# A two-layer decoder: the banded attention's scores of two groups of heads issued as one block on two halves of the TensorE array

## The chip, the cores and the metric

The kernel is one program on one core of a Trainium2 chip. Its time is device microseconds from the first to the last instruction; what is compared is the median of several executions. The engines that matter here are TensorE (PE in the profile; its weight loads stand apart as PEld), VectorE (DVE) and ScalarE (ACT), each with its own queue, worked through in order and tied together by semaphores.

## The reference, cut to the stage that changes

The program is a decoder of six steps on 8 sequences of 256 tokens with 512 features. The fourth, a local ("banded") attention with 32 heads of 16 features, is the one that changes:

```
x = x + _L1_attn_ref(_layernorm(x), qkv_w, proj_w, proj_b)
    q, k, v = (x @ qkv_w.T) as 32 heads of 16
    attn = einsum('bhnd,bhmd->bhnm', q, k) * scale
    m = _local_mask(8, N)               # (w - |i-j|/2)/w for i-8 <= j < i+8, else 0
    attn = softmax(where(m != 0, attn * m, -inf))
    out = einsum('bhnm,bhmd->bhnd', attn, v) @ proj_w.T + proj_b
```

## The kernel before, in words

The sequences are worked through one batch after the other, 8 batches; in this stage a software pipeline runs over them (`Banded.over`: two steps unrolled, a loop over batches 1 to 5, and three more unrolled). Each pass of it, `step(i)`, has 8 sub-steps u = 0 to 7, one for each group g of four heads.

Since a token sees only 16 neighbours, queries are cut into 8 blocks of 32, and each block meets a window of 48 keys. `QBD` holds the queries block-diagonally: for group g and block b a matrix whose columns are 4 heads x 32 queries, and whose rows are the 128 features of eight heads. Of these 128 rows only the 64 of the group's own four heads hold anything but zeros: even groups have theirs in rows 0 to 63, odd groups in rows 64 to 127. `QBD` is cleared once beforehand, and ScalarE then writes the q projections into it (L1228, eight activations for each of the four projections q0 to q3; qn serves groups 2n and 2n+1). `bKT` holds the keys in the same row order.

`scores(i, g)` (L1111 to L1119) fills one PSUM bank, `g % 2`: first a bf16 matmul against the identity that puts a large negative number where a key lies outside the band (L1116, 384 columns), then for each of the 8 blocks an fp32 matmul of 128 rows, 48 columns (L1118). The trace shows each fp32 matmul as two weight loads and two matmuls. Before it the engine waits on `scores_done`: VectorE has to have read the bank's last contents.

Then, per group: VectorE multiplies by the band's factors and so empties the bank (L1263), takes the maximum and subtracts it (L1266, L1267); ScalarE takes the exponential (L1210); two sub-steps after its scores TensorE turns the probabilities (`turn_probs`, L1129, 4 transposes) and ScalarE copies them out (L1214); three sub-steps after, TensorE multiplies by the values (`values`, L1140) and VectorE takes the heads' own blocks, divided by the sums (L1280).

Between these lie the projections, in two further PSUM banks that pass through two cyclic lists, A (k2, k3, x1, k0, k1, turn1, v0, v1) and B (q3, x0, q0, q1, turn0, proj0, proj1, q2): an item may only be started when the item before it in its own list has been copied out. TensorE's order in one pass is, by sub-step: 0: scores, k2, turn_probs, values, q3; 1: scores, k3, turn_probs, values, x0, x1; 2: scores, q0, turn_probs, values, k0; 3: scores, q1, turn_probs, values, k1; 4: turn0 and turn1 (L1167), scores, proj0, turn_probs, values; 5: scores, v0, turn_probs, values; 6: scores, proj1, turn_probs, values; 7: scores, v1, turn_probs, values, q2. All projections are recorded at L688 (`pe_project`), x at L694. ScalarE copies out the q items, x and turn; VectorE the k, v and proj items.

The first stage, a causal attention, has a matmul that bears on this one: L738 multiplies four heads of 32 rows each, issued one after the other, each on its own 32 rows of the array and into its own bank; between L722 (128 rows) ahead of it and L743 (128 rows) behind it.

Of the kernel before, what the change touches and what calls it, by code (L numbers as in the profile page):

```python
# [30 lines left out]
BLK = 32  # L31
NBLK = T // BLK
WIDE = BLK + 2 * WIN
# [331 lines left out]
def decoder(nc, x_in, ctx_t, w_qkv0, w_o0, decay, first, w_ffn, w_qkv1, w_p1, b_p1, w_q, b_q, w_kv,  # L365
            b_k, b_v, w_p, b_p, w_gate, w0, w1, wo, consts_in, out):
    rows_dram = nc.dram_tensor("sorted_rows", (SLOT_TILES * P, ROW), F32).ap()
    with ExitStack() as ctx:
# [3 lines left out]
        def sem(name):  # L372
            return ctx.enter_context(nc.semaphore(name))

        ps = ctx.enter_context(nc.psum_tensor("ps", [P, 8, 512], F32))
# [16 lines left out]
        def area(t, start, *dims, dt=F32, parts=P):  # L392

            n = int(np.prod(dims))
            words = n // 2 if dt == BF16 else n
            ap = t[0:parts, start:start + words]
            if dt != F32:
                ap = ap.bitcast(dt)
            if len(dims) == 2:
                ap = ap.rearrange("p (a b) -> p a b", b=dims[1])  # L400
            if len(dims) == 3:
                ap = ap.rearrange("p (a b c) -> p a b c", b=dims[1], c=dims[2])
            return ap
# [39 lines left out]
        QBD = area(W, 0, KT_D * 2 * NBLK, 4, BLK)  # L443
        bOn = area(W, 8192, NBLK, NH1 // 4, DH1)
        bOT = area(W, 9216, 4, T)
        bKT = area(scr, 2048, KT_D, T + 2 * WIN)
# [72 lines left out]
        r = {n: sem(f"route_{n}") for n in (  # L519
            "stats_ready", "rstd_ready", "xn_ready", "first_logits", "logits_full", "kept", "logits_ready",  # L520
            "mask_ready", "counts_full", "plan_ready", "gate_in", "gate_exp", "scattered", "gate_w")}
# [164 lines left out]
        def pe_project(pe, o, w, x):  # L686
            for k in range(KT_D):
                last = pe.matmul(o, w(k), x(k), start=(k == 0), stop=(k == KT_D - 1))  # L688
            return last

        def pe_turn(pe, o, src, by):

            for k in range(KT_D):
                last = pe.transpose(o[:, k * P:(k + 1) * P], src[:, k * P:(k + 1) * P], by)  # L694
            return last
# [399 lines left out]
        def pe_banded(pe):  # L1095
            st = banded

            def taken(i, kind, n):
                pe.wait_ge(st.free[st.bank(kind, n)], st.use(i, kind, n) + 1)

            def fill(i, kind, n):

                use = st.use(i, kind, n)
                if not (isinstance(use, int) and use == 0):
                    pe.wait_ge(st.free[st.bank(kind, n)], use)
                return ps[:, WORK + st.bank(kind, n), :]

            def done(kind, n, last):
                last.then_inc(st.full[st.bank(kind, n)], 1)

            def scores(i, g):  # L1111
                j, half = divmod(g, 2)
                if not (isinstance(i, int) and i == 0 and g < 2):
                    pe.wait_ge(st.scores_done, i * 8 + (g - 1))
                o = ps[:, g % 2, 0:NBLK * WIDE]
                pe.matmul(o, ident_b, outside, start=True, stop=False)  # L1116
                for b in range(NBLK):
                    last = pe.matmul(o[:, b * WIDE:(b + 1) * WIDE],  # L1118
                                     QBD[:, g * NBLK + b, :, :].rearrange("p h q -> p (h q)"),  # L1119
                                     bKT[:, j, BLK * b:BLK * b + WIDE], start=False, stop=b == NBLK - 1)  # L1120
                last.then_inc(st.scores_full, 1)

            def turn_probs(i, g):

                pe.wait_ge(st.probs_ready, i * 8 + (g + 1))
                if not (isinstance(i, int) and i == 0 and g < 2):
                    pe.wait_ge(st.turned_done, i * 8 + (g - 1))
                for m in range(KT_D):
                    last = pe.transpose(ps[:, 2 + g % 2, m * P:(m + 1) * P],  # L1129
                                        PB[g % 2][:, 2 * m:2 * m + 2, :].rearrange("p b k -> p (b k)"), ident)  # L1130
                last.then_inc(st.turned_full, 1)

            def values(i, g):
                pe.wait_ge(st.turned_done, i * 8 + (g + 1))
                if g % 4 == 0:
                    pe.wait_ge(st.v_rows[g // 4], i * (16 * st.PARTS) + 16 * st.PARTS)
                if not (isinstance(i, int) and i == 0 and g < 2):
                    pe.wait_ge(st.pv_done, i * 8 + (g - 1))
                for m in range(KT_D):
                    last = pe.matmul(ps[:, 6 + g % 2, m * P:(m + 1) * P], PTB[g % 2][:, m, :],  # L1140
                                     VW[:, m * 8 + g, :, :].rearrange("p r c -> p (r c)"), start=True, stop=True)
                last.then_inc(st.pv_full, 1)

            def work(i, kind, n):
                if not st.has(i, kind, n):
                    return
                if kind == "q" and n == 0:
                    taken(i, "x", 1)
                if kind == "proj":
                    taken(i, "turn", n)  # L1150
                if kind == "x":
                    pe.wait_ge(st.xn_ready, i * TT + (n + 3))
                o = fill(i, kind, n)
                c = slice(n * P, (n + 1) * P)
                if kind == "x":
                    last = pe_turn(pe, o, xn[:, n, :], ident)
                elif kind == "q":
                    last = pe_project(pe, o[:, 0:T], lambda k: Wqkv1[:, k, c], lambda k: xnT[:, k, :])
                elif kind == "k":
                    last = pe_project(pe, o[:, 0:T], lambda k: Wqkv1[:, k, D + n * P:D + (n + 1) * P], lambda k: xnT[:, k, :])  # L1160
                elif kind == "v":
                    last = pe_project(pe, o, lambda k: xnT[:, k, c], lambda k: Wqkv1[:, k, 2 * D:3 * D])
                elif kind == "turn":
                    if n == 0:
                        pe.wait_ge(st.pv_done, i * 8)
                    for b in range(4):
                        last = pe.transpose(o[:, b * P:(b + 1) * P],  # L1167
                                            bOn[:, 4 * n + b, :, :].rearrange("p g d -> p (g d)"), ident)
                elif kind == "proj":
                    last = pe_project(pe, o, lambda k: bOT[:, k, c], lambda k: Wp1[:, k, :])  # L1170
                done(kind, n, last)

            first = {0: [("k", 2)], 1: [("k", 3)], 2: [("q", 0)], 3: [("q", 1)], 4: [("proj", 0)], 5: [("v", 0)],
                     6: [("proj", 1)], 7: [("v", 1)]}
            second = {0: [("q", 3)], 1: [("x", 0), ("x", 1)], 2: [("k", 0)], 3: [("k", 1)], 7: [("q", 2)]}

            def step(i):
                now, behind = st.has(i, "S"), st.has(i, "turn")
                for u in range(8):
                    if u == 4:  # L1180
                        work(i, "turn", 0)
                        work(i, "turn", 1)
                    if now:
                        scores(i, u)
                    for item in first[u]:
                        work(i, *item)
                    if u < 2 and behind:
                        turn_probs(i - 1, 6 + u)
                    if u >= 2 and now:
                        turn_probs(i, u - 2)  # L1190
                    if u < 3 and behind:
                        values(i - 1, 5 + u)
                    if u >= 3 and now:
                        values(i, u - 3)
                    for item in second.get(u, ()):
                        work(i, *item)

            pe.wait_ge(zero_keys, 1)
            st.over(pe, step)

        def act_banded(act):
# [760 lines left out]
        ident_b = area(scr, 15296, P, dt=BF16)  # L1962
        outside = area(scr, 15024, NBLK * WIDE, dt=BF16)
# [799 lines left out]
```

## Time and profile before

| | us |
|---|---|
| three executions: median (lowest to highest) | 2407.05 (2402.83 to 2426.67) |
| the profiled execution | 2413.1 |
| its span from first to last instruction | 2411.3 |
| TensorE busy in the span | 2106.9 |
| VectorE busy in the span | 1729.7 |
| ScalarE busy in the span | 1183.4 |
| banded stage with scores on TensorE, from first to last L1118 | 705.5 to 1131.0 |

The views used are the page of the whole execution; the chain of work that ended last; sums of waits; busy time by stretch; groups of instructions by line; and the timeline, in which neighbouring instructions of one line are merged into one row: start, length, engine, line, operation, tiles, shape, count, and in brackets the idle time before it and what ended that. Matmuls overlap in the pipeline, so the start of one row and the start of the next say how long a piece held the engine; the lengths overlap.

### The profile page before, as it was taken

The page shows a single profiled execution, that of the slowest core. Times are in us where ns is not written, and L with a number is a line of the kernel's source. Part 1 is how long each engine was busy: PE and PEld are TensorE (multiplying, and loading weights), DVE is VectorE, ACT ScalarE, POOL GpSimd, SP SyncE. Part 2 cuts the span into 40 slices and gives each one's busy share as a digit, 9 for nine tenths or more (in the row PEclk, how much of TensorE's full clock was granted, in tenths as well). Part 3 has the DMA queues.
Part 4 walks back from the last instruction along what each step waited for, and adds up shares of the span by engine and source line. Part 5 has one row for each costly group of instructions (what it writes and reads, how often), then busy time and mean ns, then how long its engine had stood idle before and what let it go on. Part 6 is the DMA issues. An engine that isn't in the chain of part 4 may idle for free.

```text
span 2411.3 us, 36353 instructions
## 1 busy us (share of the span) xinstructions
PE 2106.9 (87%) x11945; PEld 1673.4 (69%) x11960; DVE 1729.7 (72%) x2715; ACT 1183.4 (49%) x2150; POOL 687.1 (28%) x892
## 2 busy tenths in 40 slices
PE   6999999852799999999489999960899999999997
PEld 4776767641368777777267888850788888888885
DVE  4577777787846666666357776421899999999996
ACT  2444444423544333333233434311788888888884
POOL 1022222115520000000221221005145465465553
PEclk9999999965999999999799999655999999999998
DMA  5000000004200000000443334046124233143110
GB/s 224 1 1 9 9 9 9 10 9 180 105 13 13 13 13 13 13 14 13 64 99 85 78 87 85 2 179 244 37 78 180 71 138 145 43 150 135 43 48 5
DMA packets 85466, 160.68 MB, mean 67 GB/s; under 512 B 39482, under 2 KB 64314, under 8 KB 81152
## 3 DMA queue, kind: packets, MB, share of 16 engines
q1 hardware_dynamic: 68448, 113.75, 15.4%
q0 software_dynamic: 11312, 35.55, 4.1%
q10 hardware_dynamic: 5616, 10.23, 1.5%
q8 instruction: 51, 0.84, 0.1%
q14 instruction: 39, 0.32, 0.0%
HBM read 98.51 MB, written 33.18 MB: 55 GB/s over the span
## 4 chain that ended last, share of the span: by engine, by line
PE 76%; DVE 10%; POOL 4%; ACT 3%; issue 3%; DMA 2%; SPq 1%; DVEq 0%; ACTq 0%; POOLq 0%; PEldq 0%; another core or an unknown queue 0%
PE ps L688 23%; PE ps L2406 9%; PE ps L2408 9%; PE ps L2407 9%; PE ps L1429 5%; PE ps L1118 4%; PE ps L763 3%; PE ps L1140 2%; PE ps L694 1%; PE ps L2401 1%; PE ps L1413 1%; PE ps L1441 1%; POOL sorted_rows L2290 1%; PE ps L722 1%; PE ps L1129 1%
## 5 line engine op out<-in xcount | busy, mean ns | idle before, releaser
L2520 DVE TENSOR_TENSOR ring<-W,ring 128x1024 fp32r<-128x1024 f32 x390 | 468.2, 1248 | 30.3 <-ACT ring_last L2480 19.3
L2480 ACT CAST ring<-W 128x1024 fp32r x390 | 397.4, 1052 | 123.6 <-PE ps L2408 114.8
L688 PE MATMUL ps<-scr,W 128*128 128x256 f32 (+1 forms) x1408 | 331.3, 379 | 10.1 <-DVEq L1777 2.0
L688 PEld LDWEIGHTS ps<-scr,W 128*128 128x128 f32 (+1 forms) x1408 | 245.3, 184 | 44.3 <-issue 3.5
L688 PE MATMUL ps<-W,scr 128*128 128x512 f32 x512 | 253.8, 642 | 8.3 <-DVEq L1777 4.8
L2406 PE MATMUL ps<-ring,rows_turned 128*128 128x512 f32 x546 | 216.8, 397 | 6.4 <-DVE ring L2520 6.4
L2408 PE MATMUL ps<-ring,rows_turned 128*128 128x512 f32 x546 | 214.1, 392 | 0.0
L2407 PE MATMUL ps<-ring,rows_turned 128*128 128x512 f32 x546 | 214.0, 392 | 0.0
L2564 POOL TENSOR_SCALAR scr<-scr,cst 128x512 f32<-128x512 f32 x38 | 139.7, 3675 | 193.3 <-ACT scr L2463 193.1
L688 PEld LDWEIGHTS ps<-W,scr 128*128 128x128 f32 x512 | 99.8, 205 | 115.6 <-issue 104.2
L555 POOL TENSOR_TENSOR small<-small 128x2 f32<-128x2 f32 x120 | 30.8, 257 | 494.1 <-DVE small L548 487.7
L841 ACT ACTIVATE scr<-ps,small 128x128 f32<-128x128 f32 (+1 forms) x256 | 104.3, 419 | 120.2 <-DVE small L891 120.2
L1214 ACT COPY scr<-ps 128x512 f32<-128x512 f32 x64 | 37.5, 586 | 219.6 <-PE ps L1129 219.6
L1118 PEld LDWEIGHTS ps<-scr,W 128*128 128x128 f32 x1024 | 122.6, 192 | 3.3
L2406 PEld LDWEIGHTS ps<-ring,rows_turned 128*128 128x128 f32 x546 | 103.1, 189 | 27.7 <-issue 7.0
L1429 PE MATMUL ps<-W 128*128 128x33 f32 x768 | 120.4, 290 | 0.0
L1118 PE MATMUL ps<-scr,W 128*128 128x48 f32 x1024 | 120.4, 271 | 0.0
L2408 PEld LDWEIGHTS ps<-ring,rows_turned 128*128 128x128 f32 x546 | 103.1, 189 | 21.7
L2407 PEld LDWEIGHTS ps<-ring,rows_turned 128*128 128x128 f32 x546 | 103.2, 189 | 20.7
L1228 ACT ACTIVATE W<-ps,cst 128x256 f32<-128x256 f32 x256 | 96.9, 493 | 37.0 <-PE ps L688 37.0
L1429 PEld LDWEIGHTS ps<-W 128*128 128x128 f32 x768 | 112.4, 214 | 0.6 <-ACT W L1626 0.3
L2566 POOL TENSOR_TENSOR cst<-cst,scr 128x512 f32<-128x512 f32 x38 | 107.6, 2832 | 8.1 <-DMA cst<-out_x,cst 5.2
(304 smaller groups left out, 4563.9 us busy)
## 6 DMA issues: line engine op xcount, KB each, us to landing
W<-in_w SPq DMA_DIRECT2D x16, 2048.0 KB, 12.5
W<-in_wo SPq DMA_DIRECT2D x8, 2048.0 KB, 18.0
sorted_rows<-scr POOLq DMA_DIRECT2D x1, 10062.0 KB, 44.5
rowb<-sorted_rows ACTq DMA_DIRECT2D x39, 256.0 KB, 2.7
query_rows<-q_high SPq DMA_DIRECT2D x64, 128.0 KB, 3.0
key_rows<-k_high SPq DMA_DIRECT2D x64, 128.0 KB, 3.2
W<-in_w_qkv SPq DMA_DIRECT2D x2, 3072.0 KB, 11.7
W<-in_ctx_t SPq DMA_DIRECT2D x8, 512.0 KB, 3.6
```

What stands on the lines that cost most here:

```text
L688: last = pe.matmul(o, w(k), x(k), start=(k == 0), stop=(k == KT_D - 1))
L841: last = act.activation(PR[:, u % 2, h, 0:nk], scores_at(st, u)[:, h, :], ACT.Exp, bias=negmax[:, u % 2, h:h + 1], accum_out=rsum[:, t, 4 ...
L1118: last = pe.matmul(o[:, b * WIDE:(b + 1) * WIDE], QBD[:, g * NBLK + b, :, :].rearrange("p h q -> p (h q)"), bKT[:, j, BLK * b:BLK * b + WI ...
L1228: last = act.activation(QBD[:, (2 * n + h // 4) * NBLK:(2 * n + h // 4 + 1) * NBLK, h % 4, :], o[:, 0:T].rearrange("p (b q) -> p b q", b=N ...
L1429: last = pe.matmul(ps[:, 6 + j // 2, c:c + DH0 + 1], cPT[:, k, 4 * j + h, t * P:(t + 1) * P], cV[par][k][:, 4 * j + h, :], start=(k == 0), ...
L2406: pe.matmul(o, x[0], w[0], start=start, stop=False)
L2407: pe.matmul(o, x[1], w[0], start=False, stop=False)
L2408: return pe.matmul(o, x[0], w[1], start=False, stop=stop)
L2480: act.copy(ring[slot][:, 0, :], chunk_of_weights(off[c >= UPS], c)).then_inc(ex["chunk_high"], 1)
L2520: dve.tensor_tensor(ring[slot][:, 1, :], chunk_of_weights(off[c >= UPS], c), ring[slot][:, 0, :].bitcast(F32), ALU.subtract).then_inc(ex[" ...
L2564: ch.done(pool.tensor_scalar(YS, YS, gate_of[:, i:i + 1], None, ALU.mult))
L2566: ch.done(pool.tensor_tensor(XR, XR, YS, ALU.add))
```

## The change

`scores` takes a pair of groups, j, and is issued at u = 0, 2, 4 and 6 instead of at every u. It waits until VectorE has emptied both banks (`scores_done` at 2j of the batch rather than one less than g), issues both masks, and then for each block the matmul of the even group and that of the odd one. These now take 64 rows instead of 128: rows 0 to 63 of `QBD` and `bKT` for the even group, into bank 0, and rows 64 to 127 for the odd group, into bank 1. The rows left out held zeros in `QBD`, so the sums are the same. Each group's last matmul still raises `scores_full`. Nothing changes on the other engines but the numbers of lines below.

```diff
-            def scores(i, g):
-                j, half = divmod(g, 2)
-                if not (isinstance(i, int) and i == 0 and g < 2):
-                    pe.wait_ge(st.scores_done, i * 8 + (g - 1))
-                o = ps[:, g % 2, 0:NBLK * WIDE]
-                pe.matmul(o, ident_b, outside, start=True, stop=False)
+            def scores(i, j):
+
+                if not (isinstance(i, int) and i == 0 and j == 0):
+                    pe.wait_ge(st.scores_done, i * 8 + 2 * j)
+                for half in range(2):
+                    pe.matmul(ps[:, half, 0:NBLK * WIDE], ident_b, outside, start=True, stop=False)
                 for b in range(NBLK):
-                    last = pe.matmul(o[:, b * WIDE:(b + 1) * WIDE],
-                                     QBD[:, g * NBLK + b, :, :].rearrange("p h q -> p (h q)"),
-                                     bKT[:, j, BLK * b:BLK * b + WIDE], start=False, stop=b == NBLK - 1)
-                last.then_inc(st.scores_full, 1)
+                    for half in range(2):
+                        r = slice(64 * half, 64 * half + 64)
+                        last = pe.matmul(ps[:, half, b * WIDE:(b + 1) * WIDE],
+                                         QBD[r, (2 * j + half) * NBLK + b, :, :].rearrange("p h q -> p (h q)"),
+                                         bKT[r, j, BLK * b:BLK * b + WIDE], start=False, stop=b == NBLK - 1)
+                        if b == NBLK - 1:
+                            last.then_inc(st.scores_full, 1)
...
-                    if now:
-                        scores(i, u)
+                    if now and u % 2 == 0:
+                        scores(i, u // 2)
```

On TensorE the loop's pass begins, before the change, with one group's mask (L1116) and its eight fp32 matmuls (L1118), then k2 (L688):

```order
L1116 MATMUL ps<-scr 128x384 [waits banded_scores_done]
L1118 MATMUL ps<-scr,W 128x48 x8
L1105 REGISTER_ALU
L688 MATMUL ps<-scr,W 128x256 [waits banded_work0_free]
L688 MATMUL ps<-scr,W 128x256 x3
```

After it, the same place reads (L1120 is the line of the fp32 matmuls now):

```order
L1116 MATMUL ps<-scr 128x384 [waits banded_scores_done]
L1116 MATMUL ps<-scr 128x384
L1120 MATMUL ps<-scr,W 128x48 x16
L1105 REGISTER_ALU
L688 MATMUL ps<-scr,W 128x256 [waits banded_work0_free]
L688 MATMUL ps<-scr,W 128x256 x3
```

Two masks and sixteen fp32 matmuls stand together, behind one wait.

At u = 2 and 3 TensorE has, before the change, q0, turn_probs (L1129), values (L1140), k0, then the scores of group 3, then q1 (`banded_work1_free` is list B, `banded_work0_free` list A):

```order
L688 MATMUL ps<-scr,W 128x256 [waits banded_work1_free]
L688 MATMUL ps<-scr,W 128x256 x3
L1129 MATMUL ps<-cst,scr 128x128 [waits banded_turned_done,banded_probs_ready]
L1129 MATMUL ps<-cst,scr 128x128 x3
L1140 MATMUL ps<-scr 128x128 [waits banded_pv_done,banded_turned_done]
L1140 MATMUL ps<-scr 128x128 x3
L688 MATMUL ps<-scr,W 128x256 [waits banded_work0_free]
L688 MATMUL ps<-scr,W 128x256 x3
L1116 MATMUL ps<-scr 128x384 [waits banded_scores_done]
L1118 MATMUL ps<-scr,W 128x48 x8
L688 MATMUL ps<-scr,W 128x256 [waits banded_work1_free]
```

After the change, the same place (L1132 and L1143 are the old L1129 and L1140):

```order
L688 MATMUL ps<-scr,W 128x256 [waits banded_work1_free]
L688 MATMUL ps<-scr,W 128x256 x3
L1130 REGISTER_ALU [waits banded_probs_ready]
L1132 MATMUL ps<-cst,scr 128x128 [waits banded_turned_done]
L1132 MATMUL ps<-cst,scr 128x128 x3
L1143 MATMUL ps<-scr 128x128 [waits banded_pv_done,banded_turned_done]
L1143 MATMUL ps<-scr 128x128 x3
L688 MATMUL ps<-scr,W 128x256 [waits banded_work0_free]
L688 MATMUL ps<-scr,W 128x256 x3
L688 MATMUL ps<-scr,W 128x256 [waits banded_work1_free]
```

The scores of group 3 have moved ahead of q0, and k0 and q1 are neighbours. In the same way k3 follows q3 directly between u = 0 and 1.

## Rows read from the trace of the kernel before

**Rows 1.** The page's head and busy times.

```profile
span 2411.3 us, 36353 instructions
...
PE 2106.9 (87%) x11945; PEld 1673.4 (69%) x11960; DVE 1729.7 (72%) x2715; ACT 1183.4 (49%) x2150; POOL 687.1 (28%) x892
```

**Rows 2.** The chain of work that ended last, shares of the span.

```profile
PE 76%; DVE 10%; POOL 4%; ACT 3%; issue 3%; DMA 2%; SPq 1%; DVEq 0%; ACTq 0%; POOLq 0%; PEldq 0%; another core or an unknown queue 0%
```

**Rows 3.** TensorE's waits, 760 to 1130 us: total us, times, longest.

```profile
PE ps L1167 <- ACT W L1228: 8.4, 6, 1.4
```

**Rows 4.** Busy time by stretch, summed over 760 to 1140 us.

```profile
sum 380.00, PE 368.53 PEld 301.55 DVE 239.23 ACT 142.75 POOL 26.31; mean PE 46.07 PEld 37.69 DVE 29.90 ACT 17.84 POOL 3.29
```

**Rows 5.** Groups by line: count, busy us, mean ns, idle us before.

```profile
L1118 PE MATMUL ps<-scr,W 128*128 128x48 f32 x1024 | 120.4, 271 | 0.0
```

**Rows 6.** Timeline of TensorE in batch 4, from q3 to turn0.

```profile
927.03 1.89 PE L688 MATMUL ps<-scr,W 128*128 128x256 f32 x8
928.76 0.33 PE L1116 MATMUL ps<-scr 128*128 128x384 bf16 x1
928.92 1.88 PE L1118 MATMUL ps<-scr,W 128*128 128x48 f32 x16
930.64 1.96 PE L688 MATMUL ps<-scr,W 128*128 128x256 f32 x8
932.43 0.60 PE L1129 MATMUL ps<-cst,scr 128*128 128x128 f32 x4
...
933.76 1.04 PE L694 MATMUL ps<-cst,scr 128*128 128x128 f32 x8
...
936.52 1.96 PE L688 MATMUL ps<-scr,W 128*128 128x256 f32 x8
938.31 0.60 PE L1129 MATMUL ps<-cst,scr 128*128 128x128 f32 x4
...
939.64 1.89 PE L688 MATMUL ps<-scr,W 128*128 128x256 f32 x8
941.37 0.33 PE L1116 MATMUL ps<-scr 128*128 128x384 bf16 x1
...
943.25 1.96 PE L688 MATMUL ps<-scr,W 128*128 128x256 f32 x8
...
949.67 1.09 PE L1167 MATMUL ps<-cst,W 128*128 128x128 f32 x8 [1.40 <-ACT W L1228]
```

**Rows 7.** Timeline of ScalarE in the same stretch.

```profile
928.96 3.03 ACT L1228 ACTIVATE W<-ps,cst 128x256 f32<-128x256 f32 x8 [1.61 <-PE ps L688]
...
938.95 0.59 ACT L1214 COPY scr<-ps 128x512 f32<-128x512 f32 x1 [3.48 <-PE ps L1129]
...
939.86 3.02 ACT L1228 ACTIVATE W<-ps,cst 128x256 f32<-128x256 f32 x8
```

**Rows 8.** Timeline around one L738, first stage (narrow windows split rows).

```profile
200.07 0.27 PE L722 MATMUL ps<-cst,scr 128*128 128x128 f32 x1
...
200.27 0.31 PEld L738 LDWEIGHTS ps<-W,scr 32*128 32x128 f32 x8 [0.17 <-issue]
...
200.38 0.20 PEld L738 LDWEIGHTS ps<-W,scr 32*128 32x128 f32 x4
...
200.60 0.24 PE L740 MATMUL ps<-scr 3*128 3x128 bf16 x4
...
200.76 0.23 PEld L743 LDWEIGHTS ps<-scr 128*128 128x128 bf16 x4 [0.16 <-issue]
```

**Rows 9.** Timeline of TensorE in the first and the last batch.

```profile
724.06 1.99 PE L688 MATMUL ps<-scr,W 128*128 128x256 f32 x8 [0.41 <-ACT W L1228]
...
750.57 0.33 PE L1116 MATMUL ps<-scr 128*128 128x384 bf16 x1
...
1093.48 0.33 PE L1116 MATMUL ps<-scr 128*128 128x384 bf16 x1
...
1135.22 1.13 PE L1140 MATMUL ps<-scr 128*128 128x128 f32 x8 [0.80 <-DVE W L1280]
```

**Rows 10.** Timeline of VectorE: group 5's bank is emptied.

```profile
960.77 0.56 DVE L1263 TENSOR_TENSOR scr<-ps,cst 128x384 f32<-128x384 f32 x1
```

## The prediction

> **What bounds the kernel now.** First the page: TensorE is busy 2106.9 of 2411.3 us [rows 1], and 76% of the chain that ended last is its work [rows 2]. That is an average over six stages, so the banded stage is read by itself: from 760 to 1140 us TensorE is busy 368.5 of 380 us, VectorE 239 and ScalarE 143 [rows 4]. TensorE's only named wait there is 8.4 us, in 6 waits of 1.4 us, for ScalarE's query copies ahead of turn0 [rows 3]. So TensorE bounds this stage, and what it is spared counts until another engine is too late. Where that is, the timeline has to say: for each piece of TensorE work, how long before it the buffer it needs came free.
>
> A batch takes (1093.48 - 750.57) / 6 = 57.15 us [rows 9]. In it one group's scores hold TensorE from one mask to what follows, 928.76 to 930.64 = 1.88 us: 0.16 for the mask, 1.72 for the 16 loads and matmuls of L1118, 107 ns each [rows 6]. A matmul of 48 columns streams far less than one of 256, yet 8 of those at q3 take 927.03 to 928.76 = 1.73 us, 216 ns each [rows 6]; by columns 48 would need 216 x 48/256 = 40 ns. So at L1118 it is not the streaming that takes 107 ns but the load of 128 columns of fp32 weights, and there are 1024 such loads [rows 5].
>
> **What the change saves on TensorE.** Count and columns of the loads stay; they cost less only if loads for the upper and the lower half of the rows run at the same time. The trace has no case with two halves. The nearest has four quarters, L738: its 8 loads start from 200.27 on, the second four from 200.38 on, and the next line's matmuls start at 200.60 [rows 8]. So four loads share one load time, 0.11 us, and eight take two. Bounds for two halves: nothing shared, 16 x 0.107 a group as now; or all shared in twos, half of it. I take the second, since L738 is the same form of code (fp32, neighbouring calls on different rows and banks), so a pair's 32 loads take 1.72 instead of 3.44 us: 1.72 saved.
>
> Against it stands the passage between whole and split array. The last whole-array matmul ahead of L738 starts at 200.07 and streams 0.11; the first load of L738 starts at 200.27, 0.09 after that; and this load, 0.11, is not hidden behind a running matmul, as it is in an unbroken stream: 0.20 us in. Out: L740 starts at 200.60 with 128 columns of bf16 (about 0.05 and three starts of 7 ns), the next whole-array load at 200.76, again 0.09 after, and again an open load of 0.11: 0.20 [rows 8]. Each pair of scores has one way in (behind the masks) and one out: 0.40. Both masks stay, 0.33 the pair. The bounds are 0 (all hidden) and 0.40; I take 0.40, as the rows show.
>
> A pair: 2 x 1.88 = 3.76 now, 0.33 + 0.20 + 1.72 + 0.20 = 2.45 then; saved 1.3. Four pairs a batch: 5.3 us.
>
> The Trainium skill ("TensorE: Matmul & The Clock Gate", section on the 56 ns gap) says that with hardware decoding off the sequencer spends about 62 ns on each matmul, which would speak against shared loads: they want a matmul every 54 ns. By that figure a pair's 32 matmuls would take 1.98 instead of 1.72, an estimate that costs about 1 us a batch and would give some 7 us less gain. At L738 eight loads and eight matmuls passed in 0.33 us, 41 ns a pair [rows 8], which does not bear the rule out, though eight is a short run.
>
> **What the moved scores uncover.** The scores of an odd group did not only take TensorE's time, they stood between an item and the next of its PSUM list, and covered the copy. Each such place, with row times of batch 4:
>
> q0 to q1 (list B, copied by ScalarE). turn_probs starts at 938.31, ScalarE's copy of it at 938.95, then the exponential, then q0's eight activations from 939.86 to 942.88 [rows 7]. That chain hangs on turn_probs: it ends 4.57 after it. TensorE finished k0 at 941.37, then did group 3's scores, and began q1 at 943.25 [rows 6], 0.37 after the copies. Without these scores it stands at 941.37 and waits for 942.88 plus 0.06 (the same reaction as at L1167): a new wait of 1.57 us. Queued behind it are q1, turn_probs, values and k1, and so all of sub-step 3.
>
> q3 to x0 (list B). q3's activations run 928.96 to 931.99 [rows 7], 4.96 after q3's start. x0 begins at 933.76 [rows 6]; without group 1's scores TensorE would be there at 931.88. New wait 0.17.
>
> q1 to turn0: no scores of an odd group lie between q1's matmuls and L1167; the wait of 1.40 [rows 6] stays. q2 to q3 and x1 to q0 have a pair of scores between them, 2.45 instead of 1.88: more cover. The k and v items are copied by VectorE, which has a third of its time free [rows 4].
>
> The wait on `scores_done` now asks for both banks. The tightest place is the pair 6/7: it needs group 5's bank emptied. VectorE did that from 960.77 to 961.33 [rows 10], after the two groups of values of sub-step 4; counted from proj0's end, which both hang on, TensorE would be at the pair at 962.1. Slack 0.8 us, so I cost it at nothing; if VectorE is later than that, all of TensorE waits, and behind it VectorE's own scores. At the pair 2/3 group 1's bank is emptied some 3.5 us early.
>
> So a batch in the steady run gains 5.3 - 1.57 - 0.17 = 3.54 us.
>
> **The sum.** Six batches (1 to 6): 21.2 us. Batch 0 has no values between q3 and x0, so there the cover for q3's copies is thinner: a wait of about 1.46; and q1 waits already, 0.41 us [rows 9], so that the 1.88 us taken from in front of it give nothing: 5.3 - 1.46 - 1.88 + 0.17 (a small wait for VectorE that goes) = 2.1. In batch 7 most projections are gone and TensorE waits for VectorE's own blocks at its end [rows 9]; VectorE's 4.5 us a group then set the time, and only the start of the pair helps: 0.5. Sum 23.8 us. The stages do not overlap (each waits for the last x of the one before), so this goes straight to the end. Against the profiled execution: 2413.1 - 23.8 = 2389.3, a ratio of 0.990. That execution lies 6 us over the median; on the median 2407.05 it is 2383.
>
> **The rivals.**
> Loads of the two halves don't overlap. Then the pair costs 0.4 more than now, 1.6 a batch, and the waits of 1.74 come all the same: 3.3 x 6 = 20, with batch 0 (1.6 + 3.2) and batch 7 (1) about 26 us slower: 2433. It speaks for it that no row shows halves of 64 rows; against it L738. It decides from the load's mean spacing: above about 85 ns the change is a loss. Chance 0.11.
> The loads overlap only in part: an fp32 matmul is two loads into the same rows, and if the second holds up the other half's first, four loads take three load times. Then a pair saves 0.86 - 0.4 = 0.46, 1.84 a batch, and the waits eat it: 2407, no change. L738 shows four first loads ahead of four second ones, so it is unlikely: 0.07.
> VectorE becomes late for the joint wait. The own blocks of two groups and the statistics of the next layer norm lie close ahead of the odd groups' multiply. 1 to 2 us a batch: 2390 to 2398. 0.12.
> The passages cost less, as the open loads are partly hidden behind the mask or the drain is shorter with 64 rows: up to 1.6 a batch, so 2371. 0.08.
> The forecast, 2377 to 2389 with pitch and waits each off by a little: 0.62.
>
> **How the numbers follow.** The forecast gives 2383. The range leaves out the first rival and the outer half of the fourth and of the second: 2372 to 2404. Differences of about 1%, 24 us, can be told from no change here; the forecast lies just at that border. Faster by over 1%: half of the forecast's cases and the fourth rival, 0.40; within 1%: the other half, the third and the second, 0.49; slower: the first, 0.11.
>
> **What would show it.** In the profile after: a pair's block from mask to the next L688 of 2.4 to 2.5 us (4.2 if loads don't overlap); idle time of about 0.17 us ahead of the first split load and the first whole one; a wait of TensorE on L1228's copies (the line shifts by three) of about 1.6 us at q1 and 0.2 at x0 in each batch, beside the 1.4 at turn0, some 3.1 us a batch in sum against 1.4 now; a batch of 53.6 us. The forecast is wrong if TensorE waits on VectorE's multiply ahead of the masks, or if the spacing of the 32 loads is not near 54 ns.

## The result, and the profile after

The changed kernel takes 2389.75 us in the median of 7 executions (2385.8 to 2399.73) against 2415.12 (2402.83 to 2426.67) of the kernel before; the ratio is 0.9908, 95% interval 0.9882 to 0.9935. Two later series of executions (a2 and a3 below) gave 0.9898 (0.9855 to 0.9940) and 0.9896 (0.9869 to 0.9923). The profiled execution took 2399.73 us.

The page's head, busy times and chain, to be read against [rows 1, 2]:

```profile
span 2397.9 us, 36353 instructions
...
PE 2076.3 (87%) x11945; PEld 1623.6 (68%) x11960; DVE 1731.7 (72%) x2715; ACT 1183.4 (49%) x2150; POOL 688.5 (29%) x892
...
PE 73%; DVE 11%; ACT 5%; POOL 4%; issue 4%; DMA 2%; SPq 1%; DVEq 0%; ACTq 0%; POOLq 0%; PEldq 0%; another core or an unknown queue 0%
```

As many instructions as before, on TensorE too. TensorE is busy 30.6 us less, and the time in which at least one weight load runs is down by 50 us. Its share of the chain is down from 76% to 73%, and ScalarE's is up from 3% to 5%: part of the time that TensorE was spared it now spends waiting for ScalarE. The sums of TensorE's waits from 760 to 1110 us say where (L1231 is the old L1228, the copies of q; L1170 the old L1167, turn0), against [rows 3]:

```profile
PE ps L1170 <- ACT W L1231: 8.4, 6, 1.4
PE ps L688 <- ACT W L1231: 8.4, 6, 1.4
...
PE ps L1116 <- DVEq L1268: 0.6, 1, 0.6
```

The wait at turn0 is as it was; the second row is new, six times 1.4 us at q1. The timeline of TensorE, from k0 of batch 3 (883.51) over its turn0 and the pair behind it to the first pair of batch 4 and the last batch, shows both waits and the pair of scores, against [rows 6] (start, length, what, count, idle before it):

```profile
883.51 1.89 PE L688 MATMUL ps<-scr,W 128*128 128x256 f32 x8
886.80 1.99 PE L688 MATMUL ps<-scr,W 128*128 128x256 f32 x8 [1.40 <-ACT W L1231]
...
893.25 1.09 PE L1170 MATMUL ps<-cst,W 128*128 128x128 f32 x8 [1.40 <-ACT W L1231]
894.18 0.49 PE L1116 MATMUL ps<-scr 128*128 128x384 bf16 x2
894.60 1.99 PE L1120 MATMUL ps<-scr,W 64*128 64x48 f32 x32
896.52 3.70 PE L688 MATMUL ps<-W 128*128 128x512 f32 x8
...
919.85 0.49 PE L1116 MATMUL ps<-scr 128*128 128x384 bf16 x2
...
928.80 0.60 PE L1132 MATMUL ps<-cst,scr 128*128 128x128 f32 x4
...
930.36 1.09 PE L694 MATMUL ps<-cst,scr 128*128 128x128 f32 x8
...
1079.74 0.49 PE L1116 MATMUL ps<-scr 128*128 128x384 bf16 x2
...
1108.24 0.50 PE L1116 MATMUL ps<-scr 128*128 128x384 bf16 x2 [0.65 <-DVEq L1268]
...
1125.79 1.06 PE L1170 MATMUL ps<-cst,W 128*128 128x128 f32 x8 [1.37 <-DVE W L1283]
```

A pair holds TensorE from 894.18 to 896.52 = 2.34 us, where two single groups took 3.76. Its 32 fp32 loads and matmuls stand in 896.52 - 894.60 = 1.92 us. The row of its loads gives their spacing (a single one of them lasts 0.19 us):

```profile
894.60 1.86 PEld L1120 LDWEIGHTS ps<-scr,W 64*128 64x128 f32 x32 [0.32 <-issue]
```

From the first start to the last there are 1.86 - 0.19 = 1.67 us for 31 steps, 54 ns a load. That makes 1.72 us for 32, and leaves 0.20 for the way out. k0, begun at 883.51, takes 1.73, and q1 does not follow until 886.80. A batch takes (1079.74 - 919.85) / 3 = 53.30 us against 57.15. (The last two rows are used with e8 below.)

The stage, from its first mask to the first turn0 behind the last batch, was 1139.77 - 705.45 = 434.3 us and is 411.5, 22.9 less. The spans of the two profiled executions differ by only 13.4 us, mainly since the first stage took longer in this one: its L763 matmuls (count, shortest, median and longest in ns, first and last start) end here 7.4 us later than at 512.5 before,

```profile
L763 PE MATMUL ps<-scr x768: 192/276/402, 51.9 to 519.9; 128*128 128x32 f32 x192
```

and in the second profile of the same kernel (run a2 below) they end as before:

```profile
L763 PE MATMUL ps<-scr x768: 192/276/402, 49.9 to 512.9; 128*128 128x32 f32 x192
```

So a difference of two profiled executions can't be read as the change's effect to better than some 7 us; the stage's own length and the medians can.

### The profile page after: what moved, and what is told of

Read it like the earlier page. It is cut to its first block, busy times and chain, and to the rows that moved or that the text cites. A ratio compares the mean times of both kernels' runs of the same rounds, so it can differ in the third digit from the quotient of the medians.

```text
span 2397.9 us, 36353 instructions
## 1 busy us (share of the span) xinstructions
PE 2076.3 (87%) x11945; PEld 1623.6 (68%) x11960; DVE 1731.7 (72%) x2715; ACT 1183.4 (49%) x2150; POOL 688.5 (29%) x892
## 4 chain that ended last, share of the span: by engine, by line
PE 73%; DVE 11%; ACT 5%; POOL 4%; issue 4%; DMA 2%; SPq 1%; DVEq 0%; ACTq 0%; POOLq 0%; PEldq 0%; another core or an unknown queue 0%
PE ps L688 22%; PE ps L2409 9%; PE ps L2411 9%; PE ps L2410 9%; PE ps L1432 5%; PE ps L763 3%; PE ps L1120 2%; ACT W L1231 2%; PE ps L694 1%; PE ps L2404 1%; PE ps L1416 1%; PE ps L1444 1%; POOL sorted_rows L2293 1%; PE ps L1143 1%; PE ps L722 1%
## 5 line engine op out<-in xcount | busy, mean ns | idle before, releaser
L688 PE MATMUL ps<-scr,W 128*128 128x256 f32 (+1 forms) x1408 | 332.9, 381 | 21.2 <-ACT W L1231 12.1
L688 PEld LDWEIGHTS ps<-scr,W 128*128 128x128 f32 (+1 forms) x1408 | 247.1, 185 | 60.2 <-ACT W L1231 15.3
L688 PE MATMUL ps<-W,scr 128*128 128x512 f32 x512 | 258.0, 651 | 8.5 <-DVEq L1780 4.8
L688 PEld LDWEIGHTS ps<-W,scr 128*128 128x128 f32 x512 | 102.0, 210 | 118.7 <-issue 107.1
L1231 ACT ACTIVATE W<-ps,cst 128x256 f32<-128x256 f32 x256 | 96.8, 492 | 32.4 <-PE ps L688 32.4
L763 PEld LDWEIGHTS ps<-scr 128*128 128x128 f32 x768 | 100.1, 204 | 8.9 <-issue 5.7
L763 PE MATMUL ps<-scr 128*128 128x32 f32 x768 | 99.0, 282 | 3.4 <-DVE scr L940 3.2
```

The costliest lines, as they stand in the source:

```text
L763: last = pe.matmul(ps[:, OB, c], PT[k][:, u % 2, h, :], V[:, k, c], start=(k == 0), stop=(k == len(st.blocks(t)) - 1))
L1231: last = act.activation(QBD[:, (2 * n + h // 4) * NBLK:(2 * n + h // 4 + 1) * NBLK, h % 4, :], o[:, 0:T].rearrange("p (b q) -> p b q", b=N ...
```

## The experiments

Ratios are to the kernel before, run beside them. They answer four questions: is it the shared loads that gain (e1, e2, e3, e6), what does the moved order cost (e1, e7), is there more to gain in the waits on the query copies (e4, e5, e8), and does it repeat (a2, a3).

### e1: the new order without the split

```diff
-                                         QBD[r, (2 * j + half) * NBLK + b, :, :].rearrange("p h q -> p (h q)"),
-                                         bKT[r, j, BLK * b:BLK * b + WIDE], ...
+                                         QBD[:, (2 * j + half) * NBLK + b, :, :].rearrange("p h q -> p (h q)"),
+                                         bKT[:, j, BLK * b:BLK * b + WIDE], ...
```

> The changed kernel with its order of work (pairs of groups, two banks, every second sub-step) but with all 128 rows in each fp32 matmul, so without the split of the array. My theory (the gain is the shared loads, the moved order only costs): a pair holds TensorE for 3.76 us as two single groups do, the new wait at q1 stays at about 1.4 us a batch and the one at x0 at about 0.2, so batches 1 to 6 lose about 1.6 us each and batch 0 three to five: 13 to 15 us slower than before, ratio 1.005 to 1.007. Rival (the order itself is part of the gain, for example because VectorE gets two groups at once): at or below 1.000.

Measured: 2444.58 us, ratio 1.0129 (1.0094 to 1.0164). The direction is that of my theory, the size twice it (31 us for 13 to 15). The timeline of TensorE, one batch apart and with the piece behind a pair:

```profile
849.22 1.10 PE L1170 MATMUL ps<-cst,W 128*128 128x128 f32 x8 [1.40 <-ACT W L1231]
850.15 0.49 PE L1116 MATMUL ps<-scr 128*128 128x384 bf16 x2
850.48 3.67 PE L1120 MATMUL ps<-scr,W 128*128 128x48 f32 x32
853.98 5.36 PE L688 MATMUL ps<-W 128*128 128x512 f32 x8
859.18 0.60 PE L1132 MATMUL ps<-cst,scr 128*128 128x128 f32 x4
...
880.43 0.49 PE L1116 MATMUL ps<-scr 128*128 128x384 bf16 x2
...
939.54 0.49 PE L1116 MATMUL ps<-scr 128*128 128x384 bf16 x2
```

A pair on 128 rows takes 853.98 - 850.15 = 3.83 us: moving two groups together shares nothing by itself. The batch from 880.43 to 939.54 takes 59.11, 1.96 more than 57.15, which is the new waits (1.6) and 0.07 a pair. But four of the batches 1 to 6 take 60.8, and the last batch, with pairs of 3.83 us too, takes 1172.98 - 1120.30 = 52.7 from its first mask to turn0, where the kernel before takes 1139.77 - 1093.48 = 46.3: 6 us that the expectation had put at nothing. For the 60.8 the rows above say why: the eight matmuls of proj0, 3.5 us everywhere else, take 853.98 to 859.18 = 5.2. The granted clock (the column behind the engines' busy times) was down there, by the view of stretches:

```profile
855.00:859.00 4.00, 4.00 (x8) 1.67 (x7) 0.78 (x2) 0.00 (x0) 0.00 (x0) 0.70 0.00 0
```

0.70 over four microseconds is a time at 1.2 GHz and the rest at 2.4. Ahead of it TensorE had waited 1.4 us, done turn0 and turn1 (0.93 us), and then had a pair of 3.8 us, little but loads with 48 columns behind each. Whether the wait is needed for the fall e1 doesn't tell; e7 does.

### e2: the split without pairs

The kernel before with each group's fp32 matmuls on its own 64 rows:

```diff
+                    r = slice(64 * half, 64 * half + 64)
                     last = pe.matmul(o[:, b * WIDE:(b + 1) * WIDE],
-                                     QBD[:, g * NBLK + b, :, :].rearrange("p h q -> p (h q)"),
-                                     bKT[:, j, BLK * b:BLK * b + WIDE], ...
+                                     QBD[r, g * NBLK + b, :, :].rearrange("p h q -> p (h q)"),
+                                     bKT[r, j, BLK * b:BLK * b + WIDE], ...
```

> The kernel before, in its old order, with the fp32 matmuls of each single group cut to the group's own 64 rows: the loads of only one half are in a row, so nothing is there to share them with. My theory: the load of 64 rows costs the same 107 to 112 ns as that of 128, and each of the 64 groups pays a passage into the split array and out of it, 0.33 us as measured at the pairs of the changed kernel: about 18 to 21 us slower than before, ratio 1.007 to 1.009, a group's block 2.2 us against 1.88. Rival (a load of fewer rows is cheaper by itself, and that is the gain): a block of 1.3 to 1.6 us and a ratio of 0.99 or less.

Measured: 2434.92 us, ratio 1.0078 (1.0052 to 1.0103). One group in the timeline:

```profile
815.87 0.33 PE L1116 MATMUL ps<-scr 128*128 128x384 bf16 x1
816.12 1.98 PE L1119 MATMUL ps<-scr,W 64*128 64x48 f32 x16
818.03 1.99 PE L688 MATMUL ps<-scr,W 128*128 128x256 f32 x8
```

2.16 us against 1.88. A load of 64 rows is no cheaper than one of 128, and the passage into the split array and out of it costs 0.28 a group. The rival falls. The stage's batches lay at 59.7 and 63.0 us in turn. In the three longer ones the clock was down as well: the group of scores behind turn0, 845.72 to 848.83 in one of them, took 3.11 us instead of 2.16, so here it fell within a single group of 2.2 us, not behind a run of 3.8.

### e3: the halves one behind the other

```diff
-                for b in range(NBLK):
-                    for half in range(2):
+                for half in range(2):
+                    for b in range(NBLK):
```

> The changed kernel with the two loops of a pair exchanged: all eight blocks of the even group, then all eight of the odd one, still on 64 rows each and in the same places of the order. If loads are shared only between neighbours in the queue (my theory): nothing overlaps but at the seam, the 32 loads take 3.4 us, a pair 4.0 instead of 2.34, and the kernel is slower than before by the passages and the new waits, 0.3 x 4 + 1.6 = 2.8 us a batch, some 22 to 28 us in all, ratio 1.009 to 1.012. Rival (TensorE's queue looks far enough ahead to run the two halves side by side whatever their order): pairs of 2.3 us and the changed kernel's ratio of 0.991.

Measured: 2465.11 us, ratio 1.0189 (1.0141 to 1.0236). A pair in the timeline:

```profile
895.68 0.49 PE L1116 MATMUL ps<-scr 128*128 128x384 bf16 x2
896.10 3.36 PE L1120 MATMUL ps<-scr,W 64*128 64x48 f32 x32
899.40 3.60 PE L688 MATMUL ps<-scr,W 128*128 128x256 f32 x8
902.79 0.72 PE L1132 MATMUL ps<-cst,scr 128*128 128x128 f32 x4
```

The same instructions as in the changed kernel, in another order: 32 loads in 3.30 us instead of 1.92, a pair in 3.72. What is shared is the seam: the loads of one half start 112 ns apart, and the odd half's first starts at 897.48, with three of the even half's sixteen still to come, so that its first four run beside the even half's last. So the sharing needs both halves' loads close together in the queue. The expected pair of 4.0 was a little high, the expected total (22 to 28 us) too low against 51, and the clock has a part in it: from 899.40 eight matmuls of 256 columns take 3.39 us, where 1.8 is usual, at a granted clock of 0.66 in this stretch:

```profile
899.00:904.00 5.00, 5.00 (x23) 4.13 (x23) 1.87 (x5) 0.45 (x1) 0.28 (x1) 0.66 0.19 38
```

### e6: alternating in twos

```diff
-                for b in range(NBLK):
-                    for half in range(2):
+                for n in range(2 * NBLK):
+                    for half in ((n // 2) % 2,):
+                        b = 2 * (n // 4) + n % 2
```

> The changed kernel with a coarser alternation: two blocks of the even group, two of the odd one, and so on (runs e3 showed that eight and eight share no load). Each fp32 matmul is two loads, so four loads into one half stand ahead of each load of the other. If the queue lets only the next load pass (the loads of neighbours are shared at the seams alone): 32 loads in 16 runs of loads with 7 seams of one shared load each, about 2.7 us for the loads of a pair against 1.72, and with the waits of 1.4 us the time is near that of the kernel before, ratio 0.998 to 1.004. If the queue looks further ahead than four loads: pairs of 2.34 us and 0.990.

Measured: 2399.3 us, ratio 0.9929 (0.9901 to 0.9957).

```profile
889.26 0.49 PE L1116 MATMUL ps<-scr 128*128 128x384 bf16 x2
889.68 2.02 PE L1121 MATMUL ps<-scr,W 64*128 64x48 f32 x32
891.63 3.70 PE L688 MATMUL ps<-W 128*128 128x512 f32 x8
```

By the ratios e6 is 5 to 8 us behind the changed kernel. In the profile the stage takes 1125.56 - 709.00 = 416.6 us, some 5 longer: 1 is the pairs, and 4 lie in the last batch, where one pair took 4.37 us at the lower clock (see e8).

### e4, e5, e8: the copies of q0 and q1 first

On ScalarE, at sub-steps 2 and 3, before `turned` and `probs`:

```diff
+                    if u in (2, 3):
+                        work(i, "q", u - 2)
...
                     for item in items.get(u, ()):
-                        work(i, *item)
+                        if u not in (2, 3):
+                            work(i, *item)
```

e4 and e8 are this on the changed kernel, e5 on the kernel before.

> The changed kernel with one move on ScalarE: at sub-steps 2 and 3 the eight copies of q0 and q1 are made first, ahead of the copy of the turned probabilities and the exponential, instead of behind them. My theory says that the gain left open lies in the two waits of 1.4 us on these copies, at q1 and at turn0: from q0's end TensorE has turn_probs, values and k0 to do, 3.06 us, and the copies would end 3.2 us after it. Both waits fall to about 0.2: 2.4 us a batch for batches 1 to 6, and in batch 0 the wait of 2.29 us and with it the 1.6 us of lower granted clock go. 17 to 19 us faster than the changed kernel, ratio to the kernel before about 0.983. Rival 1 (the wait only moves: values and turn_probs now wait for ScalarE's late copy and exponential): 0.989 to 0.991. Rival 2 (VectorE bounds a batch of less than 53 us): 0.987.

> The kernel before with the same move on ScalarE and nothing else. Here only the wait at turn0 is open (1.4 us, batches 1 to 6), since group 3's scores cover q0's copies: 1.2 us a batch, 7 to 8 us in all, ratio 0.997. If this kernel gains as much as the move gains on the changed kernel (0.992), the move is worth the same without the pairs, and the wait at q1 is not what the pairs uncovered; by my theory it gains less than half of that.

> The changed kernel with the copies first, a second time, since its gain over the changed kernel (11 us) was less than the 17 to 19 us expected and its profile had a fall of the granted clock in the last batch that the changed kernel's did not have, though the instructions and the idle times ahead of it were the same. Expected: 0.983 to 0.985, a batch of 50.6 us; if the last batch is 46 to 47 us here instead of 51.4, that fall comes and goes between executions.

Measured: e4 2378.02 us, ratio 0.9847 (0.9821 to 0.9873); e8 2376.85 us, 0.9842 (0.9817 to 0.9866); e5 2410.01 us, 0.9969 (0.9947 to 0.9991). The changed kernel with the copies first (e4, e8) is the fastest version. In e8, TensorE's waits from 760 to 1055 us are, whole:

```profile
PE ps L688 <- DVE scr L1296: 0.8, 1, 0.8
PE ps L694 <- DVE scr L1296: 0.4, 1, 0.4
PE ps L694 <- ACT W L1231: 0.2, 1, 0.2
```

and a stretch of 50 us in its middle has TensorE at 49.83:

```profile
900.00:950.00 50.00, 49.83 (x344) 38.00 (x343) 35.33 (x88) 21.60 (x52) 4.80 (x12) 1.00 0.08 15
```

The waits did not move, they are gone, and VectorE with 35 of 50 us is no bound. In e4, the first masks of two batches running start at 808.22 and 858.85: 50.63 us a batch, 2.7 less than the changed kernel, as the two waits of 1.4 say. In e5 a batch went from 57.15 to 921.93 - 866.09 = 55.84, 1.3 less:

```profile
866.09 0.33 PE L1116 MATMUL ps<-scr 128*128 128x384 bf16 x1
...
921.93 0.33 PE L1116 MATMUL ps<-scr 128*128 128x384 bf16 x1
```

So the move is worth half as much without the pairs: the wait at q1 is what the pairs uncovered. (e5's stage is 8.4 us shorter in the profile; its median gains 4.7, with an interval of 2 to 13.) In all, e4 and e8 gained 11 to 13 us on the changed kernel, not 17 to 19: the last batch is longer, in both profiles. In e8:

```profile
1084.40 1.13 PE L1143 MATMUL ps<-scr 128*128 128x128 f32 x8 [1.38 <-DVE W L1286]
1086.18 0.82 PE L1116 MATMUL ps<-scr 128*128 128x384 bf16 x2 [0.65 <-DVEq L1271]
1086.93 3.65 PE L1120 MATMUL ps<-scr,W 64*128 64x48 f32 x32
1090.52 4.90 PE L688 MATMUL ps<-W 128*128 128x512 f32 x8
...
1107.84 1.94 PE L1170 MATMUL ps<-cst,W 128*128 128x128 f32 x8 [1.37 <-DVE W L1286]
```

The pair's matmuls take 3.6 us and proj1 4.7 at the lower clock; the same instructions behind the same idle times (1.38, 0.65) ran at full clock in the three profiles of the changed kernel. From this pair's mask to turn0 it is 1107.84 - 1086.18 = 21.66 us, against 1125.79 - 1108.24 = 17.55 in the changed kernel: 4.1 lost here of the 5 to 8 that are missing. The two profiles of copies-first agree with each other, and the three of the changed kernel with each other, so my guess that it comes and goes is not borne out. But the move of the copies is not what it hangs on: in e6, which has them in their old place, the same pair behind the same idle times (1.38, 0.65) is slow in the same way, 4.37 us to proj1 at 1108.24,

```profile
1103.87 0.82 PE L1116 MATMUL ps<-scr 128*128 128x384 bf16 x2 [0.65 <-DVEq L1269]
```

and e7's last pair, 7.22 us, is too. In all of these the clock falls as the pair begins. Why it falls there in these kernels and not in the changed one stays open.

### e7: the new order without the split, copies first

The edits of e1 and e4 together.

> Pairs on all 128 rows, so without the split, but with ScalarE's copies of q0 and q1 first. The pairs on 128 rows were 31 us slower than the kernel before, and the waits (1.6 us a batch) explain only half of it; in the rest the granted clock was down at places. If the fall of the clock hangs on these waits of TensorE, it goes with them, and this kernel comes to that of the old order with copies first: a batch of about 56.1 us (55.84 there), ratio 0.997 to 1.000. If it hangs on the 3.8 us in which loads alone set the pace, it stays: batches of 56.1 and 58 us in turn, ratio 1.002 to 1.006.

Measured: 2430.25 us, ratio 1.0040 (1.0017 to 1.0064). No wait of TensorE was left from 760 to 1055 us, and yet:

```profile
828.49 3.80 PE L1120 MATMUL ps<-scr,W 128*128 128x48 f32 x32
832.10 3.54 PE L688 MATMUL ps<-scr,W 128*128 128x256 f32 x8
```

and in the view of stretches:

```profile
825.00:831.00 6.00, 5.93 (x50) 5.51 (x49) 2.74 (x8) 4.05 (x10) 0.00 (x0) 1.00 0.00 0
831.00:836.00 5.00, 5.00 (x24) 4.30 (x24) 2.34 (x5) 0.33 (x1) 0.00 (x0) 0.66 0.00 0
```

Four of the batches 1 to 6 take 58.14 us, by the masks of their first pairs, and two 56.5: with these the old order's 55.84 is nearly met, with 58.14 it isn't. TensorE was busy 5.93 of the 6 us ahead of the fall. So the clock can fall behind a run of 3.8 us in which weight loads set the pace, without idle time: it did at the end of four of the stage's 32 pairs, and in e1, with the waits, at the end of four too. Taking the waits away did not lessen the falls. What sets those four pairs apart from the rest no run shows. The Trainium skill ("TensorE: Matmul & The Clock Gate", "Why this matters for your kernels", table of goals) warns of idle gaps between bursts of matmuls; here there was none, and the clock fell all the same.

### a2, a3: the changed kernel again

> The changed kernel once more, beside the three kernels that take it apart. Expected: the ratio of its first comparison, 0.991, pairs of 2.34 us, batches of 53.3 us. Its first profile had a first stage about 7 us longer than that of the kernel before (the last L763 at 520 us against 513); the changed lines are not in that stage, so I expect this to be the spread between executions and not to stand in this profile again; if it does, the change has an effect outside its stage.

> The changed kernel beside the two kernels with the moved copies, to compare like with like. Expected 0.990 to 0.991 against the kernel before, and 17 to 19 us more than the changed kernel with the copies first.

Measured: 2392.52 us, ratio 0.9898, and 2389.16 us, ratio 0.9896. The stage took 412.0 and 410.5 us, 22.3 and 23.8 less than before. Copies-first gained 11 to 13 us over it instead of the 17 to 19 expected, as above.

## Why the prediction was right, point by point

**The loads.** That loads cost time by their number and columns, and that two halves share it, was taken from L738, where four quarters do. Measured 54 ns a load, 1.72 us for a pair's 32, as forecast; e2 shows that it is not the fewer rows, e1 that it is not the pairing, e3 and e6 that it is the alternation. By the figure of the Trainium skill ("TensorE: Matmul & The Clock Gate", section on the 56 ns gap) of about 62 ns a matmul with hardware decoding off, weighed and not taken, it would have been 1.98: that does not bind here over 32 matmuls in a row.

**The passages.** Forecast 0.40 a pair, measured 2.34 - 0.33 - 1.72 = 0.29, and 0.28 a group in e2. The way in was priced too high: the first split load starts 894.60 - 894.18 - 0.33 = 0.09 behind the masks' share, as at L738, but the further 0.11 for an open load did not come on top. The way out was 0.20, as forecast. That gives 0.4 us a batch more.

**The uncovered copies.** The wait at q1 was forecast as 1.57 with the reaction, and is 886.80 - 883.51 - 1.73 = 1.56. At x0 (behind turn_probs and values, 1.33 us where nothing waits): 930.36 - 928.80 - 1.33 = 0.23 against 0.17. At turn0 unchanged, 1.40. That these are the moved order's price was tested: e4 and e8 take them away and gain 2.7 us a batch, e5 gains 1.3.

**The batch.** Forecast 53.6, measured 53.3; the 0.3 is the passages.

**The joint wait for both banks.** Costed at nothing with 0.8 us of slack; the waits show it once, 0.6 us, in the last batch, where VectorE is the bound.

**The first two batches and the last.** The weak part. Batch 0 was to gain 2.1 us. Its waits came as forecast, 1.5 at x0 and 2.3 at q1. In the first profile and in a2 it gained 0.9, in a3 2.6. The difference is the clock, behind the wait at q1:

```profile
733.28 3.17 PE L688 MATMUL ps<-scr,W 128*128 128x256 f32 x8 [2.29 <-ACT W L1231]
736.25 1.06 PE L1132 MATMUL ps<-cst,scr 128*128 128x128 f32 x4
```

q1 takes 2.97 us instead of 1.83, with a granted clock of 0.66 around it. Batch 1 was counted as a steady one (3.5) and gained 2.4. There VectorE's subtraction L1270 took 1.45 us in place of 0.56, k2's copy behind it came late, and k3 waited 0.8 and x1 0.4. In the same microseconds GpSimd adds the bias to X (L1357), by the timelines of VectorE and of GpSimd:

```profile
764.92 1.45 DVE L1270 TENSOR_TENSOR scr<-scr,small 128x384 f32<-128x384 f32 x1
```

```profile
763.35 2.60 POOL L1357 TENSOR_TENSOR X<-X,rowb 128x512 f32 x2 [5.73 <-DVE scr L566]
```

Each of the batches 1 to 6 has one such long L1270 (1.27 to 1.45), always beside GpSimd's addition; only in batch 1 was there no slack for it. In the kernel before only one of these subtractions was long (1.19, at 753.94), also beside the addition. The cause is read from the coincidence, not tested. The last batch gained 0.2 instead of 0.5.

**The sum.** Forecast 23.8 us; the stage gave 22.9, 22.3 and 23.8 in three profiles, the medians 21 to 26. The share that was too low in the steady batches (1.5 us) and the shares that were too high in the first two and the last (2.6) partly cancelled, so that the sum fits better than its terms is in part luck. The time itself was forecast as 2383, from a median of three executions of the kernel before, 2407.05; in seven it is 2415.12, so that a gain of 25 us gives 2389.75.

**The rivals.** Not overlapping: excluded by the pairs of 2.34 us. Its price had it been so is e3's, 51 us rather than 26, in part since the forecast for it knew nothing of the clock. Overlapping in part: excluded, also for runs of four loads (e6). VectorE late for the joint wait: 0.6 us once, in the last batch; the 1.2 us in batch 1 are waits for its copies of k2 and k3. Cheaper passages: true, by a quarter of their price.

## What to carry to other kernels

Where fp32 matmuls have few columns and half of the rows they multiply are zeros, the load of the weights sets their pace, and two such matmuls on separate halves of the rows, into separate banks and alternating in the queue, take one load's time; cutting the rows alone gains nothing and costs the passage. A block that moves also takes away the cover it gave: before moving it, look up for each item behind it when the buffer it needs came free, and add the difference to the price; then ask whether the engine that fills the buffer could do that first, which here gave another 11 us. Price such a change by stage and batch, since the first stage alone differed by 7 us between two executions.

## What was not expected of the hardware

The granted clock fell to the lower level for a time (means of 0.66 to 0.70 over 4 to 5 us) behind runs of about 3.8 us in which TensorE was busy without a break but with weight loads and 48 columns each (e7, and e1, e3). Not every such run was followed by a fall (four of 32 in e1 and in e7), and such a run is not the only place for it: in e2 it fell within a group of 2.2 us, in e4, e6 and e8 at the start of the last pair, behind idle times of 1.38 and 0.65 us. With pairs of 2.34 us it did not fall in the steady batches, nor did it in the kernel before, whose groups of 1.88 us stand apart; that this is the reason was not tested. In e3's profile, the slowest of its four executions, a batch takes 64.4 us on average, 11.1 more than in the changed kernel; its unshared loads are 5.5 of that.

TensorE shared the loads of two halves with up to four loads of one half ahead of the other's in the queue (2.37 us a pair against 2.34), and not with sixteen (3.72), where only the four at the seam ran side by side. Matmuls of the two halves passed each other on the way (e6).
